# Twelve steps of the second edge sum beside the attend pass of the low-rank mixer

**Profiler page.** How to read it: one execution, slowest core, us unless ns; L and a number is a source line. 1 busy time by engine, 2 the same in 40 slices (tenths; PEclk the granted TensorE clock), 3 DMA queues, 4 the chain that set the end, 5 groups by cost and what they waited for, 6 DMA issues and landing times. The chain is left out here.

```text
span 8147.6 us, 87209 instructions
## 1 busy us (share of the span) xinstructions
PE 5474.0 (67%) x25760; PEld 4564.1 (56%) x25760; DVE 3482.8 (43%) x8901; ACT 2886.6 (35%) x6920; POOL 3376.1 (41%) x3345
## 2 busy tenths in 40 slices
PE   4011111599789888988799441159996878888699
PEld 3010000488578666876688331038884566666578
DVE  5900000465632463337533130025554666666651
ACT  3100000344444454545455120013332555555344
POOL 0077777100102455555555447730002266666500
PEclk7555555799899998999899765569997899999899
DMA  3000000111212343333334120001212233333520
GB/s 115 9 6 6 6 6 6 54 46 49 83 58 66 95 115 96 94 93 112 104 94 86 46 87 1 8 19 56 59 49 68 73 99 99 101 102 99 78 74 32
DMA packets 405719, 519.43 MB, mean 64 GB/s; under 512 B 98870, under 2 KB 343170, under 8 KB 402818
## 3 DMA queue, kind: packets, MB, share of 16 engines
q0 software_dynamic: 135008, 236.92, 12.3%
q1 hardware_dynamic: 270241, 276.93, 11.5%
HBM read 405.15 MB, written 108.44 MB: 63 GB/s over the span
## 5 line engine op out<-in xcount | busy, mean ns | idle before, releaser
L276 POOL DMA_INDIRECT edges_g<-xn_rows,edges_idx x880 | 868.5, 987 | 1085.0 <-PE forward_s_ps L314 558.0
L1580 POOL DMA_INDIRECT messages_g<-h_rows,messages_idx x880 | 895.2, 1017 | 591.7 <-PE forward_s_ps L1749 242.2
L237 POOL DMA_INDIRECT sorted_src<-edges_record,edges_place x784 | 793.5, 1012 | 604.4 <-issue 227.3
L237 POOL DMA_INDIRECT sorted_dst<-edges_record,edges_place x784 | 797.1, 1017 | 487.7 <-issue 272.1
L999 PE MATMUL forward_f_ps<-forward_out,forward_w 128*128 128x250 f32 x3200 | 735.5, 376 | 5.0 <-issue 4.6
L1009 PE MATMUL forward_y_ps<-forward_w,forward_g 128*125 128x256 f32 x3200 | 722.7, 379 | 0.0
L1749 PE MATMUL forward_s_ps<-messages_g,messages_one 128*128 128x257 f32 x1760 | 512.4, 441 | 217.9 <-DVE messages_one L1660 211.0
L999 PEld LDWEIGHTS forward_f_ps<-forward_out,forward_w 128*128 128x128 f32 x3200 | 610.1, 191 | 82.0 <-issue 6.0
L1009 PEld LDWEIGHTS forward_y_ps<-forward_w,forward_g 128*125 128x125 f32 x3200 | 592.3, 188 | 84.8
L2412 PE MATMUL experts_y_ps<-experts_w,experts_g 128*125 128x256 f32 x1600 | 404.8, 395 | 242.5 <-issue 185.8
L1749 PEld LDWEIGHTS forward_s_ps<-messages_g,messages_one 128*128 128x128 f32 x1760 | 364.0, 216 | 305.7 <-DVE messages_one L1660 242.4
(11 more groups left out here) (460 smaller groups left out, 10751.8 us busy)
## 6 DMA issues: line engine op xcount, KB each, us to landing
mix_rows<-forward_y SPq DMA_DIRECT2D x125, 250.0 KB
qT<-attend_qT SPq DMA_DIRECT2D x100, 250.0 KB
forward_q<-qT SPq DMA_DIRECT2D x100, 250.0 KB
attend_x<-mix_rows SPq DMA_DIRECT2D x75, 250.0 KB
forward_xin<-mix_rows SPq DMA_DIRECT2D x75, 250.0 KB
edges_g<-xn_rows,edges_idx POOLq DMA_INDIRECT x880
messages_g<-h_rows,messages_idx POOLq DMA_INDIRECT x880
sorted_dst<-edges_record,edges_place POOLq DMA_INDIRECT x784
```

Source lines behind the costliest of these rows:

```text
L237: self.nc.gpsimd.indirect_dma_start(self.orders[s][0], bass.IndirectOffsetOnAxis(self.place[s][:, j:j + 1], 0), self.record[s][:, j, :], N ...
L276: self.nc.gpsimd.indirect_dma_start(self.g[n % GR][:, j, 0:D], None, self.table_d, bass.IndirectOffsetOnAxis(self.idx[:, t:t + 1], 0)).the ...
L1580: self.nc.gpsimd.indirect_dma_start(self.g[n % GR][:, j, :], None, self.table_d, bass.IndirectOffsetOnAxis(self.idx[:, t:t + 1], 0)).then_inc(
```

**Old kernel.**

| | us |
|---|---|
| time, median of 3 runs | 8149.41 (8133.34 to 8153.63) |
| the profiled execution's own time | 8149.34 |
| its span in the profile | 8147.6 |
| TensorE busy | 5474.0 (67%) |
| VectorE busy | 3482.8 (43%) |
| ScalarE busy | 2886.6 (35%) |
| GpSimd busy | 3376.1 (41%) |

**Computes.**

```python
h = features @ W_layer.T + b_layer                 # _L1_gnn_ref
v = leaky_relu(a1[row] + a2[col], 0.01)
m = segment_max(v, row)
ev = exp(v - m[row])
s = segment_sum(ev, row)
out = segment_sum((ev / s[row])[:, None] * h[col], row)

h = layernorm(x, ln1_g, ln1_b)                     # _L1_mix_ref
xm = h @ Wx + bx                                   # 8 heads of 32
q, k, v = softmax(xm @ Wq, -1), softmax(xm @ Wk, -2), xm @ Wv   # rank 4
kv = einsum('bhnr,bhnd->bhrd', k, v)
fx = einsum('bhnr,bhrd->bhnd', q, kv) @ Wo + bo + x
mix = gelu(layernorm(fx, ln2_g, ln2_b) @ W1 + b1) @ W2 + b2 + fx

x = x + out + mix
x = x + last_ffn(x)
```

**Change tried.** The calls of the steps -2 to 9 move from the forward pass to `attend_low`, half a step in each of the chunks 1 to 24: the first half of a step beside an odd chunk (`part == 0`), the second beside an even one. The forward pass starts at step 10, and so one call, 110, is left behind its last chunk in place of thirteen. In the attend pass the steps have two PSUM banks instead of four: one for the turned rows, and one that holds the sum of one bucket piece in its columns 0 to 256 and the looked-up values from column 320. New waits order the use of that second bank.

```diff
-def attend_low(nc, name, span, x_d, ...):
+def attend_low(nc, name, span, ms, x_d, ...):
...
+        ms.banks(ph, shared=True)
...  TensorE, in each chunk c
                 b = c % 2
+                s, part = (c - 1) // 2 - 2, (c - 1) % 2
+                if 1 <= c <= 2 * EARLY:
+                    ms.pe_turn(pe, s + 1, part)
                 pe.wait_ge(ln.affine, c + NOW)
...              key and query matmuls
                 if c:
                     sums_of(c - 1, 1 - b)
                     queries_turned(c - 1, 1 - b)
+                if 1 <= c <= 2 * EARLY and part == 0:
+                    ms.pe_sum(pe, s - 1, 0)
+                    ms.pe_sum(pe, s - 1, 1)
+                if 1 <= c <= 2 * EARLY and part == 1:
+                    ms.pe_look(pe, s)
                 pe.wait_ge(k_exp, c + NOW)
                 pe.wait_ge(ekT_copied, c + PREV)
                 for t in range(2):
                     mm = nc.tensor.transpose(ekps[:, t, :], ek[b][:, t * TT:(t + 1) * TT], ident[0:KP, 0:KP])
                 mm.then_inc(ekT_made, 1)
+                if 1 <= c <= 2 * EARLY and part == 1:
+                    ms.pe_sum(pe, s - 1, 2)
+                    ms.pe_sum(pe, s - 1, 3)
...  ScalarE, in each chunk c
                     ln.act_affine(act, c + 1, 1 - b, q_made)
+                s, part = (c - 1) // 2 - 2, (c - 1) % 2
+                if 1 <= c <= 2 * EARLY:
+                    ms.act_sign(act, s + 1, part)
...
                 nc.scalar.activation(ekT[b][:, :, :], ekps, ACT.Copy).then_inc(ekT_copied, 1)
+                if 1 <= c <= 2 * EARLY and part == 1:
+                    ms.act_held(act, s + 2)
+                    ms.act_fade(act, s + 1)
+                    ms.act_exp(act, s)
...  VectorE, at the end of each chunk c
                     ln.dve_norm(dve, c + 2, b)
+                s, part = (c - 1) // 2 - 2, (c - 1) % 2
+                if 1 <= c <= 2 * EARLY and part == 0:
+                    ms.dve_hold(dve, s + 2)
+                    ms.dve_peak(dve, s + 1, 0)
+                    ms.dve_add(dve, s - 1, 0)
+                    ms.dve_add(dve, s - 1, 1)
+                if 1 <= c <= 2 * EARLY and part == 1:
+                    ms.dve_peak(dve, s + 1, 1)
+                    ms.dve_chain(dve, s + 1)
+                    ms.dve_exponents(dve, s)
+                    ms.dve_add(dve, s - 1, 2)
+                    ms.dve_weight(dve, s)
+                    ms.dve_add(dve, s - 1, 3)
...
+EARLY = 12
...
-    def banks(self, ph):
-        self.hT_ps, self.look_ps = ph.ps("hT_ps", [P, 512]), ph.ps("look_ps", [P, 512])
-        self.s_ps = [ph.ps(f"s_ps{k}", [P, 512]) for k in range(2)]
+    def banks(self, ph, shared=False):
+        self.shared, self.look_at = shared, 320 if shared else 0
+        self.hT_ps = ph.ps("hT_ps", [P, 512])
+        self.s_ps = [ph.ps(f"s_ps{k}", [P, 512]) for k in range(1 if shared else 2)]
+        self.look_ps = self.s_ps[0] if shared else ph.ps("look_ps", [P, 512])
...  pe_look
             pe.wait_ge(self.read, n)
+        if self.shared and n:
+            pe.wait_ge(self.added, (n - 1) * PB + 2)
...  pe_sum
         pe.wait_ge(self.weighted, n + 1)
+        if self.shared and u:
+            pe.wait_ge(self.added, u)
+        if self.shared and k == 2:
+            pe.wait_ge(self.read, n + 2)
         if u >= 2:
             pe.wait_ge(self.added, u - 1)
...  forward_messages, on TensorE, ScalarE and VectorE alike
-                b, s = c % 2, STEPS * c - 2
+                b, s = c % 2, STEPS * c - 2 + EARLY
...
-            for s in range(STEPS * NCH - 2, NB + 1):
+            for s in range(STEPS * NCH - 2 + EARLY, NB + 1):
                 step(s, lambda: None, lambda: None)
```

More of the change, by code:

```diff
@@ L1089, in _, with attend_low @@
                 edges.dve_place(dve)
-def attend_low(nc, name, span, x_d, qT_d, mixer, c_d, gain_d, offset_d, wx_d, bx_d, wq_d, wk_d, wv_d, wo_d, bo_d):
+def attend_low(nc, name, span, ms, x_d, qT_d, mixer, c_d, gain_d, offset_d, wx_d, bx_d, wq_d, wk_d, wv_d, wo_d, bo_d):
     KP, R, NQ = 32, 4, 8
@@ L1641, in dve_exponents @@
             dve.wait_ge(self.less, n - 1)
-        vec.tensor_reduce(self.found[b][:, :, :], self.look_ps[:, 0:T8 * LOOK].rearrange("p (j k c) -> p j k c", k=2, c=3), AX_X, ALU.add).then_inc(self.read, 1)
+        vec.tensor_reduce(self.found[b][:, :, :], self.look_ps[:, self.look_at:self.look_at + T8 * LOOK].rearrange("p (j k c) -> p j k c", k=2, c=3), AX_X, ALU.add).then_inc(self.read, 1)
         dve.wait_ge(self.read, n + 1)
@@ L1671, in dve_add @@
             dve.wait_ge(self.added, u)
-        self.nc.vector.scalar_tensor_tensor(self.acc[:, ds(h, 1), :], self.acc[:, ds(h, 1), :], self.fade[n % 3][:, k:k + 1], self.s_ps[u % 2][:, None, 0:D + 1],
+        self.nc.vector.scalar_tensor_tensor(self.acc[:, ds(h, 1), :], self.acc[:, ds(h, 1), :], self.fade[n % 3][:, k:k + 1], self.s_ps[u % len(self.s_ps)][:, None, 0:D + 1],
                                             ALU.mult, ALU.add).then_inc(self.added, 1)
@@ L1736, in pe_look @@
             pe.wait_ge(self.read, n)
+        if self.shared and n:
+            pe.wait_ge(self.added, (n - 1) * PB + 2)
         for j in range(T8):
-            mm = self.nc.tensor.matmul(self.look_ps[:, j * LOOK:(j + 1) * LOOK], self.heldT[n % 2][:, j, :], self.look[:, n * PB + j // 2, :], start=True, stop=True)
+            a = self.look_at + j * LOOK
+            mm = self.nc.tensor.matmul(self.look_ps[:, a:a + LOOK], self.heldT[n % 2][:, j, :], self.look[:, n * PB + j // 2, :], start=True, stop=True)
         mm.then_inc(self.looked, 1)
@@ L1748, in pe_sum @@
         for t in range(2):
-            mm = self.nc.tensor.matmul(self.s_ps[u % 2][:, 0:D + 1], self.one[n % ONES][:, 2 * k + t, :], self.g[n % GR][:, 2 * k + t, 0:D + 1], start=(t == 0), stop=(t == 1))
+            mm = self.nc.tensor.matmul(self.s_ps[u % len(self.s_ps)][:, 0:D + 1], self.one[n % ONES][:, 2 * k + t, :], self.g[n % GR][:, 2 * k + t, 0:D + 1], start=(t == 0), stop=(t == 1))
         mm.then_inc(self.summed, 1)
@@ L3217, in network @@
         prepare_messages(nc, "prepare1", span, ms, scores, c_d)
-        attend_low(nc, "attend1", span, xn1_rows, qT1, mixer, c_d, m["ln1_g"], m["ln1_b"], m["Wx"], m["bx"], m["Wq"], m["Wk"], m["Wv"], m["Wo"], m["bo"])
+        attend_low(nc, "attend1", span, ms, xn1_rows, qT1, mixer, c_d, m["ln1_g"], m["ln1_b"], m["Wx"], m["bx"], m["Wq"], m["Wk"], m["Wv"], m["Wo"], m["bo"])
         forward_messages(nc, "forward1", span, ms, 1, 32, xn1_rows, qT1, mixer, mix1_rows, c_d, m["ln2_g"], m["ln2_b"], m["W1"], m["b1"], m["W2"], m["b2"])
```

**Forecast.** The prediction took full VectorE to bound the attend pass, and gathers and the loop between engines the tail. Moved work 83, waits 60 and clock 20, less 140 for the tail, made 23 us more: 8172 us, range 8118 to 8225.

**After the run.** Run time went up by 1.2%.

With the change the kernel takes 8234.78 us (median of 6 runs, 8230.68 to 8248.73), against 8145.72 us for the kernel before in 6 runs beside it. It is 89 us slower. The ratio of the means of the runs is 1.0115 (95% interval 1.0102 to 1.0128). The profiled execution took 8242.68 us by its own time, with a span of 8240.9 us.

The account below looks back on a forecast made before the run.

Parts of the forecast that it names:

- The side: Whole kernel: slower than the kernel before, by 23 us; chance 0.47 of slower by over 0.3%.
- the terms for the waits and the clock: Attend pass: about 60 us of waits over some ten full steps, plus 20 us for TensorE at a lower clock.
- The tail gives 140 us: Tail behind the forward pass: nearly all goes, about 140 us; one step without gathers stays, estimated at 5 us.
- 83 us of VectorE's work: Attend pass: the tail's VectorE work, about 83 us, lands on full VectorE, so the pass grows by at least that.
- About 3 us of waiting in the first half of a step: Attend pass, first half-step: second sum waits for first add, then turns and key matmuls; VectorE idle about 3 us.
- About 3 us in the second half: Attend pass, second half-step: look waits for chain, then 2.43 us of held copies precede the exponential; about 3 us.
- 20 us for a lower clock: Attend pass: waiting TensorE may run at a lower granted clock, as in the tail; 20 us.

**Why the prediction was wrong.**

The prediction was 8172 us, within 8118 to 8225; the kernel took 8234.78 us, 89 us more than the 8145.72 us of the kernel before beside it (ratio 1.0115, 1.0102 to 1.0128). The side was right, the size was not. What failed are the terms for the waits and the clock: 80 us of idle time of VectorE were forecast in the attend pass, and 137 came.

The main cause of the measured time: the tail gave up 141 us, and the attend pass grew by 217 us. Of these, 82 are VectorE's moved work. The larger part is idle time of VectorE, because TensorE and VectorE take turns at the one PSUM bank that holds both the sums and the looked-up values, and because TensorE, idle in these turns, runs at a granted clock of 0.68 instead of 0.95. With a second bank for the sums the ratio falls from 1.0115 to 1.0023; with one bank and unread matmuls in the idle stretches, which raise the clock to 0.94, it falls to 1.0047; with both it is 1.0005 (0.9987 to 1.0023). On the chip of these runs the kernel before took 8189 us, and by that scale the loss is 0.0115 x 8189 = 94 us, of which these two bring back 90 together, and 75 and 56 alone, so they overlap.

- *The tail gives 140 us, one step of about 5 us stays.* Right: 147.9 us between the forward pass's last output add and the closing part became 6.9.
- *83 us of VectorE's work land on an engine that has no room.* Right: its busy time in the attend pass rose from 88.16 to 170.26 us, by 82.
- *About 3 us of waiting in the first half of a step, as the second sum waits for the first add and VectorE then for turns and key matmuls.* The mechanism was right, the size was not. In one traced step the first add is followed by waits of 2.30 us for the second sum and 2.81 us for the keys, 5.1 us in all; the second sum took 2.05 us where the first took 1.04, and the key matmuls 1.88 instead of 1.03. Ahead of that VectorE waited 1.96 and 0.79 us for the late signals of two sums whose matmuls had ended before, which no term had.
- *About 3 us in the second half, as TensorE's look, which fetches each edge's maximum, waits for VectorE's chain of running maxima, and ScalarE's held copies delay the exponential that VectorE's weighting needs.* This mechanism failed. The look ran at 6462.19, before the chain beside it began with its scan at 6464.34, since the maxima that it fetches come from the chain of the pair of chunks before; and the weighting waited for its exponentials 0.3 us in the whole pass. VectorE waited there 1.05 and 1.14 us for the mixer's query and sum matmuls, then 1.85 and 1.17 us for the third and fourth sum and 1.77 us for the keys behind them, 7.0 us in all: the third sum waited 3.15 us until VectorE had read the looked-up values out of the same bank, and then the fourth stood behind the add before it. The looked-up values lie in other columns than the sums, but the kernel's waits go by the bank.
- *20 us for a lower clock.* This term was too small by some 36 us. The unread matmuls alone brought back 56 us (1.0115 less 1.0047, times the 8189 us of the kernel before on that chip), and they cost TensorE time themselves. The tail, at a granted clock of 0.79, had been taken as the pattern; but the attend pass went to 0.68, and there VectorE waits for the matmuls.
- Together, VectorE waited 15.1 us in the traced step, where 6 us of waits and about 2 for the clock had been forecast. Another 10 us of the miss are in the forward pass, which no term had; why is open.

The Trainium skill, page "TensorE: Matmul & The Clock Gate", section "What's actually happening", says of the clock that "the default state is throttled, and activity releases the throttle". The trace agrees: 0.95 with TensorE busy 101.20 of 102.00 us, 0.68 with stretches of 3 to 6 us in which it waits, 0.94 with these partly filled. The page "PSUM — Partial Sum Buffer" of the Trainium skill, section "PSUM bank collisions raise a hardware error", has the rule to guard PSUM by bank and quadrant, or more simply by bank, and not by address. The new waits go by bank; one price of that here is the 3.15 us above, and no run here shows such a collision.

Two rivals were tried. That the place of the first add in VectorE's list is the cause fell. With the add moved to the front of its chunk's edge work the ratio was 1.0112; the wait for the second sum shrank from 2.30 to 0.43 us, but the first add then waited 3.94 us for the signal of the first sum. The other, that GpSimd's gathers delay this signal, is open in part. With the gathers issued half a step later, the signal was on time and the chunk with the first half of a step fell from 15 to 12.4 us, but another sum's signal came late and the other chunk rose to 18 us: ratio 1.0123. With the second bank and the unread matmuls the signals were late as well, by up to 6.0 us, at a ratio of 1.0005, so the delay alone does not make the loss. In the changed kernel about 16 us of VectorE's idle time are waits for such signals; what the pass would take without the delay no run shows.

What is left even with two banks and a granted clock of 0.97 is what the prediction began with: VectorE has no room in the attend pass. Its reductions still stretch over 231.0 us instead of 104.2, some 127 us more, and that spends most of the tail's 141.

**What to carry to other kernels.**

Work of a pipeline of several engines was moved here beside a stage where one engine is full. It cost that engine's work in full, 82 us, and on top round trips between engines for the buffer that it has to share. For such a move count the round trips per step, with each matmul between them priced at the low clock. When TensorE's idle stretches grow, price the clock by the rows at its low level (2.05 against 1.04 us for the same sum) and not by a round figure. Unread matmuls put into the idle stretches show what the clock is worth, here 56 of 94 us; the share overlaps with that of the waits, so the two do not add up.

**What the runs showed of the hardware.**

While GpSimd issues a burst of eight indirect gathers, about 10 us, TensorE's matmuls can be through for 3 to 6 us before the engines that wait for them go on. TensorE, GpSimd and VectorE in the timeline of the changed kernel, around one such burst:

```profile
6471.27 0.94 POOL L1615 DMA_INDIRECT messages_g<-h_rows,messages_idx  x1 [21.83 <-PE attend_s_ps L1791]
...
6475.95 1.04 PE L1791 MATMUL attend_s_ps<-messages_g,messages_one 128*128 128x257 f32 x4
...
6480.20 0.95 POOL L1615 DMA_INDIRECT messages_g<-h_rows,messages_idx  x1 [0.31 <-issue]
...
6482.73 0.48 DVE L1707 SCALAR_TENSOR_TENSOR messages_acc<-messages_acc,messages_fade,attend_s_ps 128x257 f32 x1 [2.92 <-issue]
```

The sum's matmuls end at 6476.99, the last gather at 6481.15, and the sum's semaphore, the signal that it is done, rises at 6482.54 by the trace's record of semaphores. In all eight steps that have such a burst beside the first sum, the semaphore came 3.3 to 6.1 us late. With the gathers issued half a step later it came within 0.02 us of the matmuls' end, and the mixer's sum, now beside the burst, was late instead, by 0.8 to 4.3 us in seven steps. The kernel before has late signals too: 180 of the 440 sums of its edge steps are signalled over 1 us late by the same record. That the delay goes with the burst is shown. By what mechanism is not, and since the ends of matmuls are modelled in the trace, it is not certain either that they were through where their rows end. In the changed kernel, 13.1 us of VectorE's waits are for such a first sum, which the waits show as "issue", and 3.1 us for the mixer's sum, as "remote" and "issue".
